# A reordered beginning and ending of a graph layer with residual layer norm, with twenty transpositions in front of the first layer 1

## What was changed

In the beginning, the load of block 1 waits for W1 and those of blocks 2 and 3 for W2; the tail's load comes last, and its normalisation moves from the beginning to steps 2 to 4. No node block is worked on in step -1 (before: four); step 0 takes seven (before: four), step 1 six (before: five), and the steps behind it reach the same block numbers up to rounding. VectorE makes the low parts of the weights ahead of the table `put`. The carry of the degrees is moved behind the splits of group 0. In step 0 TensorE starts layer 1 before it turns group 1, and does twenty transpositions of the identity ahead of it. The wait for the degree table moves from the start of step 1 to its first layer 2. In step 20 the last block is handled inside the step. In the ending, `b2` of the last group is added by GpSimd to the residual rows instead of by ScalarE to layer 2's output, and 174 instead of 168 rows are scattered up to step 47.

```diff
-ROWS_WITH_GATHERS = 168
+ROWS_WITH_GATHERS = 174
-FIRST_BLOCKS = 7
+EARLY_BLOCKS = (3, 10, 16)
 def blocks_before(u):
-    return FIRST_BLOCKS + (BLOCKS - FIRST_BLOCKS) * u // FILL_STEPS
+    if u < 2:
+        return EARLY_BLOCKS[u]
+    return EARLY_BLOCKS[2] + (BLOCKS - EARLY_BLOCKS[2]) * (u - 2) // (FILL_STEPS - 2)
...
             if u < 0:
-                return [(b, b % SLOTS, b // SLOTS) for b in range(AHEAD, FIRST_BLOCKS)]
+                return []
...
-            for b in range(SLOTS - 1):
-                load_block((b, b, 0))
-            sp.dma_start(tail, x[BLOCKS * BLOCK:NODES, :].rearrange("(p r) f -> p r f", p=TAIL)).then_inc(tail_in, 16)
+            load_block((0, 0, 0))
+            sp.wait_ge(w1_in, 16)
+            load_block((1, 1, 0))
             sp.wait_ge(same_ready, 1)
...
+            sp.wait_ge(w2_in, 16)
+            for b in range(2, SLOTS - 1):
+                load_block((b, b, 0))
...
-                if phase == "fill" and live(u):
+                if u < FILL_STEPS and live(u) or u == LAST:
                     add_b2(u)
...
-                    if gathers:
+                    if gathers and u > 1:
                         gather(u + 2, par, c)
+                    elif gathers and c < 2:
+                        gather(u + 2, par, 2 * c)
+                        gather(u + 2, par, 2 * c + 1)
...
-                    if c == 2 and live(u - 1) and u - 1 >= FILL_STEPS:
+                    if c == 2 and FILL_STEPS <= u - 1 < LAST:
                         add_bias(u - 1, 1 - par)
...
+                    if u == FILL_STEPS and c == 0:
+                        root(LAST_BLOCK)
...
+            def keep_running(n):
+                for _ in range(n):
+                    nc.tensor.transpose(l2[:, 0, 0, 0:P], ident[:, :], ident[:, :])
             def layer1(s, par, c):
+                if s == 0 and c == 0:
+                    keep_running(20)
...
             def layer2(s, par, c):
                 pe.wait_ge(h_lo_done, HC * s + c + 1)
+                if c == 0 and s == 1:
+                    pe.wait_ge(cols_ready, 4)
...
-                if u == 1:
-                    pe.wait_ge(cols_ready, 4)
                 for c in range(HC):
+                    if u == 0 and c != 1:
+                        layer1(u, par, c)
                     if live(u + 1) and c % 2 == 0:
                         turn_x(u + 1, 1 - par, c)
                         turn_x(u + 1, 1 - par, c + 1)
-                    if u < 0 and c == 1:
+                    if u == 0 and c == 1:
                         turn_table(3, deg_row)
-                    if live(u):
+                    if live(u) and (u > 0 or c == 1):
                         layer1(u, par, c)
...
             def last_sums(half):
                 if half == 0:
+                    dve.wait_ge(l2_done, HC * LAST + HC)
...
-                    dve.wait_ge(biased, MC * (LAST - FILL_STEPS) + m + 1)
...
+                    if u == 1 and c == 0:
+                        finish_degrees()
```

More of the change, by code:

```diff
@@ L200, in block_rows, with fill_steps @@
             return t[b * BLOCK:(b + 1) * BLOCK, :].rearrange("(p r) f -> p r f", p=P)
[L202 to L210, removed]
+        def fill_steps(step):
+            for u in range(-1, FILL_STEPS):
                 step(u, u % 2, "fill")
@@ L282, in _ @@
                          dst[FULL * EROW - 1:EDGES].rearrange("(q e) -> q e", q=1)).then_inc(dst_in, 16)
-            for b in range(SLOTS - 1):
-                load_block((b, b, 0))
-            sp.dma_start(tail, x[BLOCKS * BLOCK:NODES, :].rearrange("(p r) f -> p r f", p=TAIL)).then_inc(tail_in, 16)
+            load_block((0, 0, 0))
+            sp.wait_ge(w1_in, 16)
+            load_block((1, 1, 0))
             sp.wait_ge(same_ready, 1)
             sp.dma_start(same_dram.rearrange("(q e) -> q e", e=EROW), same_bf[:, :]).then_inc(same_out, 16)
+            sp.wait_ge(w2_in, 16)
+            for b in range(2, SLOTS - 1):
+                load_block((b, b, 0))
             sp.dma_start(b2_row[:, :], b2.partition_broadcast(P)).then_inc(b2_wide, 16)
+            sp.dma_start(tail, x[BLOCKS * BLOCK:NODES, :].rearrange("(p r) f -> p r f", p=TAIL)).then_inc(tail_in, 16)
             for blk in ahead_blocks():
@@ L303, in step @@
                         load_block(before((b + SLOTS, slot, visit + 1)))
[L305 to L310, removed]
+            for u in range(-1, FILL_STEPS):
+                if u == 5:
+                    sp.wait_ge(tail_done, 1)
+                    sp.dma_start(out[BLOCKS * BLOCK:NODES, :].rearrange("(p r) f -> p r f", p=TAIL), tail)\
+                        .then_inc(tail_out, 16)
                 step(u, u % 2, "fill", last_fill=u == FILL_STEPS - 1)
@@ L440, in normalise_rows, with root_tail @@
                 last.then_inc(n_act, 1)
+            def root_tail():
+                act.wait_ge(tail_var, 1)
+                nc.scalar.activation(t_std[:, :], t_stats[:, :, 2], ACT.Sqrt, bias=eps[0:TAIL, :], scale=1.0 / FEAT)\
+                    .then_inc(tail_root, 1)
             def normalise_tail():
@@ L490, in _ @@
             nc.scalar.activation(w1_hi[:, 0:2], w1_raw[:, 0:2], ACT.Copy).then_inc(w_hi, 1)
+            act.wait_ge(w2_in, 16)
+            nc.scalar.activation(w2_hi[:, :, :], w2_raw, ACT.Copy).then_inc(w_hi, 1)
             split_x(0, 0, 0)
             split_x(0, 0, 1)
-            act.wait_ge(w2_in, 16)
-            nc.scalar.activation(w2_hi[:, :, :], w2_raw, ACT.Copy).then_inc(w_hi, 1)
             root((0, 0, 0))
             normalise_rows((0, 0, 0))
-            root((1, 1, 0))
             split_x(0, 0, 2)
             split_x(0, 0, 3)
+            root((1, 1, 0))
             normalise_rows((1, 1, 0))
-            act.wait_ge(tail_var, 1)
-            nc.scalar.activation(t_std[:, :], t_stats[:, :, 2], ACT.Sqrt, bias=eps[0:TAIL, :], scale=1.0 / FEAT)\
-                .then_inc(tail_root, 1)
             act.wait_ge(b1_in, 16)
@@ L522, in step @@
                         normalise_rows(before(blk))
+                    if u == FILL_STEPS and c == 0:
+                        normalise_rows(LAST_BLOCK)
                     for blk in blocks[c][1:]:
@@ L528, in step @@
                             final_row(s, t)
-            fill_steps(step, after_zero=normalise_tail)
-            root(LAST_BLOCK)
-            normalise_rows(LAST_BLOCK)
+                if u == 2:
+                    root_tail()
+                if u == 3:
+                    normalise_tail()
+            fill_steps(step)
             scatter_steps(step)
@@ L716, in _ @@
                                          ALU.mult, ALU.add).then_inc(carry_ready, 1)
-            columns(2, put[:, :, :]).then_inc(cols_ready, 1)
             dve.wait_ge(w_hi, 1)
@@ L720, in _ @@
                 .then_inc(w_lo, 1)
+            dve.wait_ge(w_hi, 2)
+            nc.vector.tensor_tensor(w1_lo[:, 0:2], w1_raw[:, 0:2], w1_hi[:, 0:2].bitcast(F32), ALU.subtract)\
+                .then_inc(w_lo, 1)
+            columns(2, put[:, :, :]).then_inc(cols_ready, 1)
+            dve.wait_ge(w_hi, 3)
+            nc.vector.tensor_tensor(w2_lo[:, :, :], w2_raw, w2_hi[:, :, :].bitcast(F32), ALU.subtract).then_inc(w_lo, 1)
+            block_stats((0, 0, 0))
+            split_x(0, 0, 0)
+            split_x(0, 0, 1)
+            block_scale((0, 0, 0))
+            block_stats((1, 1, 0))
+            split_x(0, 0, 2)
+            split_x(0, 0, 3)
             dve.wait_ge(carry_turned, 1)
@@ L724, in _, with tail_statistics, tail_scale @@
                                          ALU.mult, ALU.add).then_inc(rows_ready, 1)
[L725 to L736, removed]
             block_scale((1, 1, 0))
             block_stats((2, 2, 0))
[L739 to L747, removed]
+            def tail_statistics():
+                dve.wait_ge(tail_in, 16)
+                for n in range(0, NODE_ROWS, 2):
+                    last = pair_stats(t_stats[:, n:n + 2], tail[:, n:n + 2])
+                last.then_inc(tail_var, 1)
+            def tail_scale():
+                dve.wait_ge(tail_root, 1)
+                nc.vector.reciprocal(t_rstd[:, :], t_std[:, :]).then_inc(tail_chain, 1)
+                dve.wait_ge(tail_chain, 1)
+                nc.vector.scalar_tensor_tensor(out=t_shift[:, :], in0=t_stats[:, :, 1], scalar=-1.0, in1=t_rstd[:, :],
+                                               op0=ALU.mult, op1=ALU.mult).then_inc(tail_ready, 1)
             def split_h(s, c):
@@ L787, in rows_before_norm @@
                     dve.wait_ge(residual, s + 1)
+                elif s == LAST:
+                    dve.wait_ge(residual, FILL_STEPS + 1)
                 slot = s % HOLD
@@ L827, in edge_scale, with finish_degrees @@
                                                op0=ALU.mult, op1=ALU.mult).then_inc(e_ready, 1)
+            def finish_degrees():
+                columns(3, inv_deg[:, :, :]).then_inc(cols_ready, 1)
+                dve.wait_ge(cols_ready, 4)
```

(9 more changed lines are left out.)

## The program it belongs to

```python
x_i, x_j = x[dst], x[src]
feat = concatenate([x_i, x_j - x_i], axis=-1)
h = relu(feat @ W1 + b1)
msg = h @ W2 + b2
out = segment_sum(msg, dst, num_segments=50000)
deg = segment_sum(ones, dst, num_segments=50000)
y = x + out / (deg + 1e-8)
result = (y - mean(y)) / sqrt(var(y) + 1e-5)      # along the features
```

## Baseline

| | before |
|---|---|
| median of 3 runs | 1001.33 us (999.68 to 1002.09) |
| the profiled execution | 1000.45 us, span 998.6 us |
| TensorE matmul busy | 942.3 us (94%) |
| VectorE, ScalarE, GpSimd busy | 689.5, 660.7, 681.7 us |
| DMA | 181.03 MB, mean 181 GB/s |
| mean granted clock | 0.982 of full speed |
| chain that ended last | TensorE 90%, VectorE 3%, DMA 2%, ScalarE 2%, issue 1% |

### Profiler output for the unedited kernel

How to read it: one execution, slowest core, us unless ns; L and a number is a source line. 1 busy time by engine, 2 the same in 40 slices (tenths; PEclk the granted TensorE clock), 3 DMA queues, 4 the chain that set the end, 5 groups by cost and what they waited for, 6 DMA issues and landing times.

```text
span 998.6 us, 14109 instructions
## 1 busy us (share of the span) xinstructions
PE 942.3 (94%) x4715; PEld 791.9 (79%) x4715; DVE 689.5 (69%) x1310; ACT 660.7 (66%) x1293; POOL 681.7 (68%) x711
## 2 busy tenths in 40 slices
PE   2599999999999999999999999999999999999990
PEld 1478888888888888878888888888888888888880
DVE  5669989989989999865555565565555655555562
ACT  3777787787777777756656656556656655665662
POOL 6657666666666666667777777777777777777653
PEclk9799999999999999999999999999999999999995
DMA  7999989989989989832222323332333333333221
GB/s 234 307 317 299 322 284 334 312 303 318 325 292 320 317 293 318 293 104 69 78 80 86 92 89 91 97 93 94 98 100 97 95 102 95 99 105 100 83 71 47
DMA packets 65828, 181.03 MB, mean 181 GB/s; under 512 B 14517, under 2 KB 22346, under 8 KB 65756
## 3 DMA queue, kind: packets, MB, share of 16 engines
q1 hardware_dynamic: 35560, 109.12, 30.8%
q0 software_dynamic: 28224, 69.34, 23.4%
q10 hardware_dynamic: 1972, 1.68, 0.6%
HBM read 110.91 MB, written 76.94 MB: 188 GB/s over the span
## 4 chain that ended last, share of the span: by engine, by line
PE 90%; DVE 3%; DMA 2%; ACT 2%; issue 1%; POOL 0%; POOLq 0%; ACTq 0%; DVEq 0%
PE l L578 17%; PE l L582 17%; PE l L580 17%; PE l L594 9%; PE l L592 9%; PE l L593 8%; PE turn L568 8%; PE l L610 4%; DMA hold<-in_L_gnn_W_dram 1%; ACT node L438 1%; DVE n_stats L682 1%; DMA node<-in_x_dram 1%; DVE hold L793 0%; DVE xt_lo L701 0%; DMA out_dram<-node 0%
## 5 line engine op out<-in xcount | busy, mean ns | idle before, releaser
L578 PE MATMUL l<-xt_hi,w_hi 128*128 128x512 f32 (+1 forms) x784 | 315.1, 402 | 0.0
L582 PE MATMUL l<-xt_hi,w_lo 128*128 128x512 f32 (+1 forms) x784 | 306.6, 391 | 0.0
L580 PE MATMUL l<-xt_lo,w_hi 128*128 128x512 f32 (+1 forms) x784 | 306.1, 390 | 0.0
L457 ACT ACTIVATE h_hi<-l,b_col 128x512 fp32r<-128x512 f32 x196 | 134.2, 685 | 225.4 <-PE l L582 224.7
L751 DVE TENSOR_TENSOR h_lo<-l,h_hi 128x512 fp32r<-128x512 f32 x196 | 135.3, 690 | 189.6 <-ACT l L458 189.6
L357 POOL DMA_INDIRECT out_dram<-hold,put x196 | 198.3, 1012 | 93.9 <-issue 48.0
L350 POOL DMA_INDIRECT hold<-in_x_dram,take x196 | 191.6, 978 | 57.8 <-issue 49.5
L350 POOL DMA_INDIRECT xj<-in_x_dram,take x196 | 190.9, 974 | 53.6 <-issue 50.9
L438 ACT ACTIVATE node<-node,n_shift,n_rstd 128x256 f32<-128x256 f32 x294 | 155.1, 594 | 46.7 <-DVE n_shift L696 46.7
L701 DVE TENSOR_TENSOR xt_lo<-turn,xt_hi 128x512 fp32r<-128x512 f32 x196 | 133.4, 682 | 57.8 <-ACT xt_hi L452 57.5
L582 PEld LDWEIGHTS l<-xt_hi,w_lo 128*128 128x128 f32 x784 | 148.1, 189 | 31.2
(11 more groups left out here) (76 smaller groups left out, 875.2 us busy)
## 6 DMA issues: line engine op xcount, KB each, us to landing
node<-in_x_dram SPq DMA_DIRECT2D x97, 512.0 KB, 6.2
out_dram<-node SPq DMA_DIRECT2D x97, 512.0 KB, 5.0
same<-same_dram SPq DMA_DIRECT2D x49, 128.0 KB, 3.4
hold<-in_x_dram,take POOLq DMA_INDIRECT x196, 3.0
xj<-in_x_dram,take POOLq DMA_INDIRECT x196, 3.6
out_dram<-hold,put POOLq DMA_INDIRECT x196, 2.4
hold<-in_L_gnn_W_dram ACTq DMA_DIRECT2D x1, 1024.0 KB, 11.7
hold<-in_L_gnn_W_dram ACTq DMA_DIRECT2D x1, 512.0 KB, 16.5
```

The source lines that it names most:

```text
L457: nc.scalar.activation(h_hi[:, c], l1[:, c % 2], ACT.Relu, bias=b1_col[:, c:c + 1])
L578: nc.tensor.matmul(l1[:, c % 2, cut], w1_hi[:, k, cols], xt_hi[:, par, k, cut], start=(k == 0), stop=False)
L580: nc.tensor.matmul(l1[:, c % 2, cut], w1_hi[:, k, cols], xt_lo[:, par, k, cut], start=False, stop=False)
L582: last = nc.tensor.matmul(l1[:, c % 2, cut], w1_lo[:, k, cols], xt_hi[:, par, k, cut], start=False, stop=(k == KC - 1))
```

## Forecast, written ahead of the run

TensorE was taken to bound the kernel almost everywhere, so gains lie in its early waits and slow clock and the chain behind its last matmul: 9 + 0.7 + 2.8 = 12.5 us, so 989 us, range 984 to 995.5.

## On the chip

New time over old: 1.0025, so close to no change.

| | before | changed |
|---|---|---|
| median of 13 runs | 1001.70 us | 1003.99 us |
| ratio, 95% interval | | 1.0025 (1.0018 to 1.0032) |
| the profiled execution, its span | 1000.45 us, 998.6 us | 1002.54 us, 1000.7 us |
| TensorE matmul busy | 942.3 us | 947.1 us |
| mean granted clock | 0.982 | 0.985 |

The first rows are the timeline of the changed kernel's beginning, those that answer to the earlier trace rows (start us, us, engine, line, operation [idle before <-releaser]). Lines 578, 595 and 701 of the changed kernel are 568, 578 and 682 of before; line 585 is the twenty transpositions.

What follows compares the result with a forecast made beforehand.

Steps and rivals of the forecast that it cites:

- 9 from the beginning: Beginning: layer 1 some 4 us earlier, plus about 5 us net of TensorE's waits and slow clock removed; 9 us.
- 0.7 from the last block in step 20: Middle: the last node block moves into step 20; 0.7 us, taken as an estimate.
- 2.8 from the ending: End: GpSimd adds the bias earlier, so the last sums start about 2.8 us earlier and the last scatters follow.
- Layer 1 four microseconds earlier: Beginning: with W1 loaded before most blocks and layer 1 before the next turns, layer 1 starts some 4 us earlier.
- Five microseconds net from the waits and the slow clock of steps 0 and 1: Beginning: of 14 us of TensorE waits and slow clock, about 5 go net, as step 0 carries seven blocks, not four.
- The prediction's rival: Steps 0 and 1: late blocks from near-saturated DMA eat the 9 us and some 6 more; about 1004 us; slower 0.02.
- The transpositions: Before the first layer 1: twenty transpositions mostly fill the wait for the last splits; counted as nothing.

## Review

### Why the prediction was wrong

The forecast was 989 us, 12.5 us faster: 9 from the beginning, 0.7 from the last block in step 20, 2.8 from the ending. Measured were 1003.99 against 1001.70 us, 2.3 us slower. By the traces the forecast missed by 14.6 us: 9.45 at the beginning, which gained nothing and lost 0.45 us up to the turn back of step 1's sums, and 5.85 in steps 2 to 4, which the sum did not contain; the middle and the ending gave 0.7 us more than forecast.

**The main cause of the loss: the tail, moved into steps 2 to 4, was missing from the sum.** The prediction did not price it. The tail's root on ScalarE stands at the end of step 2 and waits for statistics that VectorE does last in step 2, behind its row sums and the edge statistics; the tail's normalisation stands likewise at the end of step 3. ScalarE works in order, so for 4.62 and 3.67 us it stood still while the turned group behind, ready on TensorE's side, was not split; TensorE stood still for 4.6 us in all, and steps 2 to 4 took 5.85 us longer than before. With the same work, but ScalarE's parts put one or two steps behind VectorE's, these two waits went away and the kernel took 997.17 us, 6.8 us less than the changed kernel and 4.4 us less than before. The spans of the profiled executions differ by 4.4 us and their landmarks by 4.5 us; the rest of the 6.8 us lies within what single runs of one kernel scatter (1002.5 to 1005.2 us for the changed one). So the order accounts for some 4.5 of the 5.85 us; what the other 1.4 us are stays open.

The Trainium skill, page "PSUM — Partial Sum Buffer", section "Engine vs sequencer instructions", states that the queues of ScalarE, VectorE and GpSimdE are strictly first in, first out. The trace agrees: the split followed the tail's root by 0.21 us, though its input had been turned by 99.4 us, 5 us before.

**The larger part of the miss: the 9 us of the beginning.** The tail explains why the kernel became slower, not why it is not at 989 us. With the tail's order mended it took 997.17 us, and the kernel before with the new ending alone took 997.86 us: the difference of 0.7 us is about what the middle gives, and with intervals of a good microsecond each way nothing is left for the reordered beginning. Both of its terms failed.

*Layer 1 four microseconds earlier: it came 0.1 us earlier.* The weights did come 5.8 us earlier (8.50 against 14.33 us), but they were no longer what came last. The loads of the blocks, put behind the weights, then fell on the gathers of the first group: the last gather of the `dst` rows took 9.1 us to land, and the first turn began at 20.04 us instead of 17.82 us. With the loads of blocks 1 to 3 held back until the first group's gathers had landed, it began at 15.46 us. After that a second thing waited in line: on ScalarE, a table load of 1.28 us, the root and the 2.08 us of block 0's rows stood, as before the change, between the first and the second pair of splits (start us, us, engine, line, operation, of the changed kernel):

```profile
22.66 1.28 ACT L431 ACT_TABLE_LOAD   x1
...
23.96 0.30 ACT L431 ACTIVATE n_std<-n_stats,eps 128x4 f32<-128x4 f32 x1
...
24.70 2.08 ACT L440 ACTIVATE node<-node,n_shift,n_rstd 128x256 f32<-128x256 f32 x4 [0.44 <-DVE n_shift L715]
...
26.68 1.06 ACT L459 ACTIVATE xt_hi<-turn 128x512 fp32r<-128x512 f32 x2
```

So layer 1 began at 28.64 us, and even with the earlier gathers only at 27.09 us. Nor did those 1.5 us last: in that run, whose blocks also came later, step 1's sums were turned back at 76.88 us, against 76.75 us in the changed kernel.

The Trainium skill, page "ScalarE: Activation LUTs", section "What ACT_TABLE_LOAD costs", has about 1283 ns for the load, which the trace agrees with (1.28 us), and a drain of about 1380 ns on top, which it does not show: the next activation began at 23.96 us, 1.30 us after the load did.

*Five microseconds net from the waits and the slow clock of steps 0 and 1: the size was zero or less.* The forecast was to take out most of 10.8 us of waits of TensorE and some 3 us of slow clock, at the price of more node blocks there (seven instead of four in step 0, six instead of five in step 1). Those waits did go; that the added blocks would cost less than was gained is what was wrong, as waits of 9.8 us stood in their place. The splits wait in line behind node blocks on ScalarE and VectorE: with four blocks in each of the two steps, step 1's sums were turned back 13.5 us earlier (63.26 against 76.75 us), TensorE's waits there fell from 9.8 to 1.2 us, and the kernel took 997.03 us. By the traces only 4.7 of the 13.5 us were left at step 20: of steps 5 to 19 seven then took 19.8 or 19.9 us instead of 19.0, and step 20 took 1.0 us more. That the blocks taken from the first two steps, 4.8 instead of 4.5 in each later one, fill those seven is likely, and was only argued. No run joined fewer early blocks with the mended order of the tail.

**The prediction's rival came out at the measured time by luck.** It had blocks that come late over nearly saturated DMA engines eat the 9 us and cost some 6 us more in steps 0 and 1: about 1004 us. The 9 us were indeed eaten there, but the other 6 us came from the tail in steps 2 to 4, and late blocks are only a part of the former. With the stores of the first sixteen blocks cut to a quarter (most of these rows left unwritten), step 2 began 3.3 us earlier and VectorE waited for no block any more between 40 and 80 us, yet TensorE's two large waits there, 3.47 and 4.00 us, were still 2.57 and 2.64 us. Around the first, ScalarE was the busier engine (7.4 us of the 8 from 44 to 52 us, VectorE 5.8), around the second VectorE (7.5 us of the 8 from 58 to 66 us, ScalarE 6.1), which there also finishes the degree table. The wait for that table, which the change moved to a later matmul, left TensorE, but its 2.2 us of work still stood ahead of a split on VectorE. How much of each wait is whose stays open.

**The transpositions: right that they are worth nothing, for a reason that was half seen.** They ended at 28.64 us and the splits at 28.58 us, so they fill a wait; they also keep the clock at its upper level: the first matmuls of layer 1 follow each other in 0.23 us, and in 0.43 us without the transpositions. But TensorE waits in steps 0 and 1 anyway, after 3.5 us of such waiting at 48 to 52 us it ran at the lower level again, and without the transpositions the kernel took 1003.76 us, no different from 1003.99 us.

**The ending and the middle: right.** Predicted 2.8 us; behind the last layer 1 the trace shows 30.4 us before and 27.2 us after, 3.2 us less, and the ending's edits alone brought the kernel before to 997.86 us, 3.7 us below 1001.53 us. In the kernel before, the bias add did stand behind four row scalings, from 974.27 to 976.34 us. For the last block in step 20, TensorE's wait there went from 1.67 to 0.63 us, 1.0 us against 0.7; the 0.7 had been an estimate without a row, so its size was luck, and no run made this edit alone.

The sum by the traces: -0.11 + 0.56 + 5.85 - 1.04 - 3.15 = 2.11 us, the difference of the spans (1000.7 and 998.6 us).

### What to carry to other kernels

Work that is moved off the beginning is not free where it lands: price each moved piece at its new place, and where two in-order engines hand it to and fro, put each half a step behind the half that it waits for, or the wait is charged to whatever stands behind it (here some 4.5 us for a few small instructions). When a load is advanced, ask which load then comes last; and when waits are taken away from one engine, count the work that the engines feeding it have to finish in that stretch, since that sets the new wait. Landmarks that recur every step, listed for both traces, find the guilty steps faster than busy shares: TensorE's busy time differs here by half a per cent.

### What the runs showed of the hardware that was not expected

A gather of 128 rows issued at about 11 us took 9.1 us to land with the loads of three blocks and the tail (1.9 MB) issued between 8.5 and 11.6 us, and 4.2 us with these held back; the same loads, issued between 20.8 and 23.0 us, then stood beside a gather issued at 22.97 us, which took 8.7 us. In the changed kernel the granted clock stood at 1.00 through waits of 1.0 and 1.3 us (36 and 41 us) and had fallen to the lower level after one of 3.5 us (52 us). A wait of 2.57 us was followed by either: it left the clock at 1.00 in the changed kernel (132 to 139 us), and with four blocks in each of the first two steps it was followed by 0.51 (117 to 124 us).
